# Gate and up of the routed experts with the weights as the stationary operand, in a recurrent two-layer kernel

## The diff under test

Gate and up of a tile become four matmuls with 128 columns of the weights stationary and the turned tokens moving, so the product lies in PSUM with the hidden units on the partitions. silu and the multiplication keep their shapes, the multiplication writes straight to `hid_t`, which has four places instead of two, and the turn of the hidden rows with its copy on VectorE is gone. The turned tokens alternate between two PSUM banks. The four pieces of the last layer's `pe_up` and `act_gelu` stand together at step 15, where two of them stood at step 16. SP issues a pair of tokens ahead of the weights of an even step, where it stood behind those of an odd step.

```diff
--- before.py
+++ after.py
@@ -1043,8 +1043,6 @@
     m.gu_ready = new_sem("moe_gu_ready")
     m.silu_done = new_sem("moe_silu_done")
     m.hid_done = new_sem("moe_hid_done")
-    m.h_turned = new_sem("moe_h_turned")
-    m.h_kept = new_sem("moe_h_kept")
     m.d_ready = new_sem("moe_d_ready")
     m.d_kept = new_sem("moe_d_kept")
     f = Shared()
@@ -1127,15 +1125,14 @@
         xs_buf = sum_space[:, 0:8 * C].rearrange("p (s c) -> p s c", s=8)
         d_buf = sum_space[:, 8 * C:12 * C].rearrange("p (s c) -> p s c", s=4)
         silu = sum_space[:, 12 * C:16 * C].rearrange("p (s n) -> p s n", s=2)
-        hid = feature_space[:, 0:2 * FI].rearrange("p (s n) -> p s n", s=2)
-        hid_t = feature_space[:, 2 * FI:4 * FI].rearrange("p (s n) -> p s n", s=2)
+        hid_t = feature_space[:, 0:4 * FI].rearrange("p (s n) -> p s n", s=4)
         xs_t = bv_now[:, 0:2 * P].rearrange("c (s n) -> c s n", s=2)
 
         pj = [ps("pj0"), ps("pj1")]
         pa = ps("pa", (P, 2, 512))
         pn, pst = ps("pn"), ps("pst")
         pb = [ps("pb0"), ps("pb1")]
-        p_gu, p_x, p_h, p_d = pj, pa[:, 0, :], pa[:, 1, :], [pn, pst]
+        p_gu, p_x, p_d = pj, [pa[:, 0, :], pa[:, 1, :]], [pn, pst]
 
 
         def pe_project_q(pe, l, k):
@@ -1789,36 +1786,30 @@
             for pair in range(2, 4):
                 sp_tokens(sp, pair)
             for k in range(NK):
+                if k % 2 == 0 and k // 2 + 4 < NK // 2:
+                    sp_tokens(sp, k // 2 + 4)
                 if k + RING < NK:
                     sp_weights(sp, k + RING)
                 if k % 2 == 1:
-                    if (k + 7) // 2 < NK // 2:
-                        sp_tokens(sp, (k + 7) // 2)
                     sp_keep(sp, k // 2)
 
         def pe_turn_x(pe, k):
             pe.wait_ge(m.x_in[k // 2 % 4], 16 * (k // 8 + 1))
-            if k >= 1:
-                pe.wait_ge(m.x_kept, k)
-            pe.transpose(p_x[:, 0:P], xs_buf[:, k % 8, :], g.ident).then_inc(m.x_turned, 1)
+            if k >= 2:
+                pe.wait_ge(m.x_kept, k - 1)
+            pe.transpose(p_x[k % 2][:, 0:P], xs_buf[:, k % 8, :], g.ident).then_inc(m.x_turned, 1)
 
         def pe_expert_up(pe, k):
             pe.wait_ge(m.x_kept, k + 1)
             pe.wait_ge(m.w_in[k % RING], 16 * (k // RING + 1))
             if k >= 2:
                 pe.wait_ge(m.hid_done, k - 1)
-            pe.matmul(p_gu[k % 2][:, :], xs_t[:, k % 2, :], w_now[:, k % RING, 0:2 * FI], start=True, stop=True).then_inc(m.gu_ready, 1)
-
-        def pe_turn_h(pe, k):
+            for c in range(4):
+                last = pe.matmul(p_gu[k % 2][:, P * c:P * c + P], w_now[:, k % RING, P * c:P * c + P], xs_t[:, k % 2, :], start=True, stop=True)
+            last.then_inc(m.gu_ready, 1)
+
+        def pe_expert_down(pe, k):
             pe.wait_ge(m.hid_done, k + 1)
-            if k >= 1:
-                pe.wait_ge(m.h_kept, k)
-            for c in range(2):
-                last = pe.transpose(p_h[:, P * c:P * c + P], hid[:, k % 2, P * c:P * c + P], g.ident)
-            last.then_inc(m.h_turned, 1)
-
-        def pe_expert_down(pe, k):
-            pe.wait_ge(m.h_kept, k + 1)
             if k == 0:
                 pe.wait_ge(s.y_done, LAST)
             if k == 1:
@@ -1826,7 +1817,7 @@
             if k >= 2:
                 pe.wait_ge(m.d_kept, k - 1)
             for c in range(2):
-                last = pe.matmul(p_d[k % 2][:, 0:C], hid_t[:, k % 2, P * c:P * c + P],
+                last = pe.matmul(p_d[k % 2][:, 0:C], hid_t[:, k % 4, P * c:P * c + P],
                                  w_now[:, k % RING, 2 * FI + C * c:2 * FI + C * c + C], start=c == 0, stop=c == 1)
             last.then_inc(m.d_ready, 1)
 
@@ -1837,8 +1828,6 @@
                 pe_expert_up(pe, k)
             if 0 <= k - 2 < NK:
                 pe_expert_down(pe, k - 2)
-            if 0 <= k - 1 < NK:
-                pe_turn_h(pe, k - 1)
 
         def pe_flip(pe, k):
 
@@ -1858,11 +1847,8 @@
             if k == 13:
                 pe_turn(pe, *LAST3, s.xh1_done, s.xt_ready, 1, 4, s.t1_done)
             if k == 15:
-                pe_up(pe, *LAST3, 0)
-                pe_up(pe, *LAST3, 1)
-            if k == 16:
-                pe_up(pe, *LAST3, 2)
-                pe_up(pe, *LAST3, 3)
+                for c in range(4):
+                    pe_up(pe, *LAST3, c)
             if k == 19:
                 for j in range(4):
                     pe_down(pe, *LAST3, j)
@@ -1898,7 +1884,7 @@
             act.wait_ge(m.x_turned, k + 1)
             if k >= 2:
                 act.wait_ge(m.gu_ready, k - 1)
-            act.activation(xs_t[:, k % 2, :], p_x[:, 0:P], ACT.Copy).then_inc(m.x_kept, 1)
+            act.activation(xs_t[:, k % 2, :], p_x[k % 2][:, 0:P], ACT.Copy).then_inc(m.x_kept, 1)
 
         def act_expert_step(act, k):
             if k + 1 < NK:
@@ -1918,27 +1904,19 @@
             if k == 13:
                 act_turned(act, *LAST3, s.t1_done, y1_t[:, :], G1, BE1, s.y1t_done)
             if k == 15:
-                act_gelu(act, *LAST3, 0)
-                act_gelu(act, *LAST3, 1)
-            if k == 16:
-                act_gelu(act, *LAST3, 2)
-                act_gelu(act, *LAST3, 3)
+                for c in range(4):
+                    act_gelu(act, *LAST3, c)
             for tile in FLIP_AT.get(k, ()):
                 act.wait_ge(f.flipped, tile + 1)
                 n = TB * SEQ(tile) + TB - 4 * HALF(tile) - 4
                 act.activation(g.s1[:, n:n + 4, :].rearrange("p n c -> p (n c)"), pb[tile % 2][:, :], ACT.Copy).then_inc(f.kept, 1)
 
         def dve_expert_step(dve, k):
-            if 0 <= k - 2 < NK:
-                dve.wait_ge(m.h_turned, k - 1)
-                if k - 2 >= 2:
-                    dve.wait_ge(m.d_ready, k - 3)
-                dve.tensor_copy(hid_t[:, k % 2, :], p_h[:, 0:2 * P]).then_inc(m.h_kept, 1)
             if k < NK:
                 dve.wait_ge(m.silu_done, k + 1)
-                if k >= 2:
-                    dve.wait_ge(m.h_turned, k - 1)
-                dve.tensor_tensor(hid[:, k % 2, :], silu[:, k % 2, :], p_gu[k % 2][:, FI:2 * FI], ALU.mult).then_inc(m.hid_done, 1)
+                if k >= 4:
+                    dve.wait_ge(m.d_ready, k - 3)
+                dve.tensor_tensor(hid_t[:, k % 4, :], silu[:, k % 2, :], p_gu[k % 2][:, FI:2 * FI], ALU.mult).then_inc(m.hid_done, 1)
 
         def dve_final_stats(dve, k):
             dve.wait_ge(s.x_ready, LAST - 3 + k)
```

## The program it belongs to

```python
xs = x * scores                      # scores = sigmoid(max of the router's logits)
order = jnp.argsort(topk_ids)        # one expert for each token
sorted_x = xs[order]
g = _grouped_mm(sorted_x, routed_gate_w, tokens_per_expert)
u = _grouped_mm(sorted_x, routed_up_w, tokens_per_expert)
d = _grouped_mm(jax.nn.silu(g) * u, routed_down_w, tokens_per_expert)
routed_out = d[inv]                  # inv undoes the sort
return (shared_out + routed_out).reshape(b, s, h)
```

## The kernel as it stood

| what | value |
|---|---|
| median of 3 runs | 1368.44 us |
| profiled execution: time / span | 1367.03 us / 1365.0 us |
| busy: PE, PEld, DVE, ACT, POOL | 1177.6, 684.1, 892.1, 650.2, 345.8 us |
| mean granted clock | 0.929 |
| expert tiles: first and last gate/up matmul start | 1223.8 us, 1330.3 us |
| in 1223 to 1331 us: PE busy | 97.1 of 108 us |

### One profiled run, no edit

One profiled execution on the slowest core, in us unless ns is written; L12 is line 12 of the kernel. 1 busy time (PEld: TensorE's weight loads), 2 busy tenths in 40 slices (PEclk: granted clock), 3 DMA queues, 4 the chain that ended last, 5 costly groups with the idle time before them and its releaser, 6 DMA issues.

```text
span 1365.0 us, 37479 instructions
## 1 busy us (share of the span) xinstructions
PE 1177.6 (86%) x14742; PEld 684.1 (50%) x14742; DVE 892.1 (65%) x2236; ACT 650.2 (48%) x1195; POOL 345.8 (25%) x332
## 2 busy tenths in 40 slices
PE   5679999999836637798999999999999999989896
PEld 3233333334224425465666566666566666556564
DVE  4667777787157665677666777667776777635544
ACT  3136566566622214544565445555455455524442
POOL 2000000000013330134343445234433334322314
PEclk9579999999978757899999999999999999979998
DMA  3311111000060000000000000000000000027672
GB/s 90 116 37 38 37 36 28 25 21 2 1 194 0 0 9 27 3 8 6 9 25 12 8 22 12 2 20 3 8 5 18 8 5 18 21 90 210 180 235 70
DMA packets 53200, 56.60 MB, mean 41 GB/s; under 512 B 6017, under 2 KB 40125, under 8 KB 53053
## 3 DMA queue, kind: packets, MB, share of 16 engines
q1 hardware_dynamic: 51293, 52.18, 13.0%
q0 software_dynamic: 1024, 2.10, 0.5%
q10 hardware_dynamic: 736, 0.23, 0.1%
HBM read 42.56 MB, written 11.73 MB: 40 GB/s over the span
## 4 chain that ended last, share of the span: by engine, by line
PE 48%; DVE 7%; issue 3%; ACT 2%; POOL 2%; DMA 1%; POOLq 0%; DVEq 0%; SPq 0%; ACTq 0%
PE lt_pa L1196 10%; PE lt_pb L1266 7%; PE lt_pb L1275 6%; PE lt_pn L1216 4%; PE lt_pn L1212 3%; PE lt_pj L1810 2%; PE lt_pj L1173 2%; PE lt_pst L1234 2%; PE lt_pj L1160 2%; PE lt_pj L1180 2%; PE lt_pb L1256 2%; DVE lt_a_m L1472 1%; DVE lt_xh L1533 1%; POOL lt_xs L2153 1%; PE lt_pb L1245 1%
## 5 line engine op out<-in xcount | busy, mean ns | idle before, releaser
L468 ACT ACTIVATE probs<-p 128x512 f32<-128x512 f32 (+3 forms) x384 | 175.6, 491 | 154.1 <-PE p L412 115.3
L490 DVE TENSOR_REDUCE rowmax<-p 128x2 f32<-128x256 f32 (+5 forms) x192 | 176.1, 954 | 70.9 <-PE p L397 70.0
L1472 DVE TENSOR_TENSOR lt_a_m<-lt_pa,g_tri_incl 128x512 f32<-128x512 f32 x192 | 132.5, 690 | 103.7 <-PE lt_pa L1196 103.0
L1196 PE MATMUL lt_pa<-lt_by_parity 32*64 32x128 f32 x3072 | 176.9, 300 | 16.5 <-DVE lt_a_m L1472 12.9
L1196 PEld LDWEIGHTS lt_pa<-lt_by_parity 32*64 32x64 f32 x3072 | 81.1, 133 | 129.4 <-DVE lt_a_m L1472 56.4
L409 PE MATMUL p<-g_qpack,g_kpack 75*128 (+4 forms) x384 | 121.7, 335 | 26.1 <-ACT probs L468 15.8
L1649 POOL TENSOR_TENSOR lt_rstd<-lt_rstd,g_minus_half 128x4 f32<-128x4 f32 x48 | 49.1, 1022 | 375.1 <-DVE lt_rstd L1512 375.1
L394 PE MATMUL p<-g_kpack,g_qpack 72*128 (+4 forms) x384 | 107.6, 354 | 15.2 <-DMA g_kpack<-parts_dram 9.5
L1266 PE MATMUL lt_pb<-lt_y_t,lt_w 128*128 128x512 f32 x192 | 102.9, 640 | 0.0
L409 PEld LDWEIGHTS p<-g_qpack,g_kpack 75*128 (+1 forms) x384 | 36.9, 97 | 120.5 <-issue 56.5
L1275 PEld LDWEIGHTS lt_pb<-lt_w,g_attn 128*128 128x128 f32 x768 | 89.4, 192 | 10.5 <-issue 10.5
(11 more groups left out here) (346 smaller groups left out, 2353.2 us busy)
## 6 DMA issues: line engine op xcount, KB each, us to landing
lt_by_parity<-in_L_ffn_routed_w_dram SPq DMA_DIRECT2D x48, 384.0 KB, 4.0
g_qpack<-parts_dram SPq DMA_DIRECT2D x72, 64.0 KB
g_kpack<-parts_dram SPq DMA_DIRECT2D x72, 64.0 KB
moe_sorted_x<-g_zeros SPq DMA_DIRECT2D x6, 512.0 KB, 6.7
lt_w<-in_L_attn_W_dram SPq DMA_DIRECT2D x12, 256.0 KB, 2.9
lt_sum_space<-moe_sorted_x SPq DMA_DIRECT2D x24, 128.0 KB, 4.1
moe_sorted_out<-lt_sum_space SPq DMA_DIRECT2D x24, 128.0 KB, 3.7
parts_dram<-probs SPq DMA_DIRECT2D x6, 256.0 KB, 3.4
```

Source lines behind the costliest of these rows:

```text
L468: act.activation(probs[:, 4 * (s % 2) + r, P * j:512], p2[n % 2][:, P * j:512], ACT.Exp).then_inc(exp_done, 1)
L490: dve.tensor_reduce(rowmax[:, h:h + n, qt], src, X, ALU.max).then_inc(sc1_reduced, 1)
L1196: last = pe.matmul(pa[64 * par:64 * par + 64, bank, P * slot:P * slot + P], k_t[k % 2][rows_, CH * ch:CH * ch + CH], qz[k % 2][rows_, par: ...
L1472: dve.tensor_tensor(a_m[:, ch % 2, :, :, :, :].rearrange("p b s w i -> p b (s w) i"), pa[:, :, 0:VAR * CH].rearrange("p r (v i) -> p r v i ...
```

## Timing with the edit

The kernel now needs 1.3% less time.

The changed kernel takes 1347.8 us, median of 4 runs (1347.68 to 1353.56), beside 1368.52 us for the kernel before in the same comparison (1365.82 to 1373.42): a ratio of 0.9868, estimated over the runs of both kernels, with a 95% interval from 0.9835 to 0.99 (the two medians alone give 0.985). The medians lie 20.7 us apart, where 10 us were forecast, and the time is outside the range.

The account below looks back on a forecast made before the run. TensorE was taken to bound the expert tiles' stage. 9 us less work, 3 us of waits won and perhaps a 1.3 us stall saved, against 3 us for DMA, gave about -10 us: 1358.5 us, range 1353.5 to 1363.5 us.

Parts of the forecast that it names:

- The waits for the copy: Expert tiles: down waits in 12 places, 8.2 us in all, for VectorE's copy; 3 us counted as won.
- TensorE's work: Expert tiles: two turning records go (0.22 us), gate/up cost 0.03 us more; net 0.19 us a tile, 9 us overall.
- Transfers: Expert tiles: a 1.45 us step would want some 360 GB/s, dense stretches move about 270; 3 us taken back.
- The earlier issue of tokens: Second profiled stretch of the expert tiles: tokens issued earlier may save a stall of about 1.3 us.
- the way to a slower time that the prediction named: Gate and up: weight loads stay exposed, a record costs 0.16 us or more; about 1378 us; chance of slower 0.06.

## Looking back

### Why the prediction was right in its direction and wrong in its size

The main cause of the gain is that VectorE's copy of the turned hidden rows no longer stands between the multiplication and down. With such a copy put back into the changed kernel, in its old place in VectorE's order and without any turn on TensorE, the kernel took 1361.8 us instead of 1347.8, and the tiles' stage (from the first gate/up matmul to the first gather of results, in one trace of each kernel) 108.7 us instead of 95.5. Up to 2.7 us of these 13.2 us, by an estimate, are a stretch of 6.5 us at half the granted clock, which only that trace has. Before the change the stage took 113.4 us, so the whole gain in it is 17.9 us. It was mostly the copy's place, not its time: put right behind the multiplication of the same tile, the same 48 copies of 0.42 us left the stage at 97.2 us and the kernel at 1351.6. In its old place the copy of tile k - 2 came behind the multiplication of tile k - 1, which waits for that tile's gate, up and silu, and behind a piece of other work put in between the steps. So TensorE's down, though two steps behind gate and up, hung on work of the tile just before it. Without the copy down needs only a multiplication that is two steps old.

**The waits for the copy: the step that failed.** The prediction saw 8.2 us of waits of down for the copy and counted 3 us of them as won, because VectorE's long pieces between the steps would still delay the multiplication. The copy was worth 13.2 us of stage, some 10.5 us without the estimate for the slower clock. In the changed kernel TensorE waits 0.3 us for the multiplication, in one place: a late multiplication has two steps to catch up, a late copy had none. And the 8.2 us were no upper bound either: with TensorE's shorter steps and the copy kept, the waits for it came to 12.2 us.

**TensorE's work: right for a step, wrong as a share of the gain.** The prediction had eight records of gate and up at 0.89 us with their loads hidden, and 0.19 us less a step; measured were 0.89 us and steps of 1.45 us instead of 1.63. It multiplied that by 48 tiles and said that the 9 us reach the end. They do not, by themselves. With two turning records put back in each tile, 10.6 us of work, the kernel took 1349.9 us instead of 1347.8, within the scatter, and the stage was 3.4 us longer: at 98.9 us it was still 14.5 us below that of before, with as much work on TensorE in each step (1.67 us, before 1.63) and no copy. With the copy kept, all that the rest of the change did left the stage at 108.7 of 113.4 us. TensorE being busy all the time in one dense stretch of before did not show that its work was the limit of the whole stage.

**Transfers.** The prediction took 3 us back for DMA. With half of each tile's weights loaded the stage was 4.0 us shorter, about that size. The form was another: TensorE never waits for weights in the changed kernel's trace; late are the stores of results, for which ScalarE waits 20.7 us, 2.8 us of it reaching down. The earlier issue of tokens was put at 1.3 us, the one stall of before; with the old order put back the stage grew by 4.5 us, since at the new pace the tokens come late seven times, for 5.9 us in all. So it was a useful part of the change, and undersized for the same reason as the copy: a wait counted at the old pace.

**Gelu.** That the four gelu pieces of the last layer now stand in one step was not in the sum. Split again over two steps, they cost 1.8 us of stage, with two more table loads of 1.28 us on ScalarE.

The shares don't add up to 17.9 us (13.2 + 3.4 + 4.5 + 1.8 = 22.9). The slower clock is part of the surplus; that the parts also lengthen each other's waits is likely, and no run here shows it. That weights loaded anew for each matmul would slow the kernel, the way to a slower time that the prediction named, did not happen: a record took 0.11 us, not 0.16. What the second PSUM bank for tokens and the four places for the product are worth by themselves was not tried.

### What to carry to other kernels

A wait seen on the busy engine is priced by the order of the queue that it waits on: ask behind which other tile's work the awaited instruction stands, and how many steps of slack its consumer has, before counting only the visible idle time. Work taken off the busiest engine reaches the end only as far as no other wait fills the gap; putting that work back alone, with no dependency, measures this directly. When steps get shorter, transfers that were late once can be late often, as the tokens were here (seven times instead of once), so their order of issue has to be settled in the same change.

### What the runs showed of the hardware

Float32 matmuls whose stationary operand changes every time and that move 128 columns ran at 0.11 us a record in a row of eight (0.89 us) at a granted clock of 1.00, the pace of 32 such records elsewhere in the kernel (3.57 us).

Records of TensorE can hide waits. In steps of the changed kernel that were held up, the eight records of gate and up span 1.13 us in the timeline, in most others 1.06 us, so 89.5 us busy in the stage's window of 94 us overstates its work somewhat. The Trainium skill, Perfetto Trace Analysis, section "Tensor Engine Instruction (MATMUL, LD_WEIGHTS)", says that the profiler estimates the end of a matmul and does not observe it; the trace agrees as far as 10.6 us of added records raised the busy time of the stage by 6.9 us only, from 89.5 to 96.4 us.

Stores of 128 KB, issued on the queue that also carries the weights, landed after a median of 4.3 us, and 2.6 us when the weights were halved.

Where VectorE's copy was put back in its old place, the granted clock fell from 1.00 to 0.50 (2.4 and 1.2 GHz) within a microsecond behind a wait in which TensorE had stood for 2.2 us, and came back 6.5 us later; eight records of gate and up took 1.92 us there instead of 1.06 us in the timeline. In the kernel before, which has a wait of 2.4 us in its stage, the clock stayed at 1.00.
